# Pair numbers in the low one-hots, a fixed first item, 13 norms on ScalarE, results in four loads

**Trace summary.** One profiled execution on the slowest core, in us unless ns is written; L12 is line 12 of the kernel. 1 busy time (PEld: TensorE's weight loads), 2 busy tenths in 40 slices (PEclk: granted clock), 3 DMA queues, 4 the chain that ended last, 5 costly groups with the idle time before them and its releaser, 6 DMA issues.

```text
span 387.8 us, 7848 instructions
## 1 busy us (share of the span) xinstructions
PE 297.3 (77%) x2036; PEld 248.3 (64%) x2041; DVE 154.1 (40%) x494; ACT 186.0 (48%) x704; POOL 189.3 (49%) x245
## 2 busy tenths in 40 slices
PE   8886040499999998789999996771033999999993
PEld 6535030499999985556776764340032999999963
DVE  1894000111211122889999999960000111121204
ACT  2654010499978650344444644640013799785600
POOL 5037777005555560485687773077770045445520
PEclk9998755599999999999999998687565899999998
DMA  6926322146666616100000000153222456656247
GB/s 198 290 112 191 107 68 63 42 123 170 176 178 168 176 42 172 52 1 2 0 1 3 1 30 20 64 156 96 66 76 46 117 158 173 181 158 172 84 107 247
DMA packets 23558, 41.53 MB, mean 107 GB/s; under 512 B 4065, under 2 KB 6113, under 8 KB 23522
## 3 DMA queue, kind: packets, MB, share of 16 engines
q1 hardware_dynamic: 19426, 32.68, 30.0%
q0 software_dynamic: 4096, 8.40, 7.0%
HBM read 33.72 MB, written 7.34 MB: 106 GB/s over the span
## 4 chain that ended last, share of the span: by engine, by line
PE 51%; another core or an unknown queue 18%; DVE 17%; ACT 4%; issue 4%; POOL 3%; DMA 2%; SPq 1%; DVEq 0%; POOLq 0%; ACTq 0%
PE banks L1085 17%; PE banks L1076 17%; PE banks L1198 3%; DVE prod L931 2%; DVE local L935 2%; DVE lo_hot L764 2%; DMA y_back<-y_rows 2%; PE banks L995 2%; PE banks L1093 2%; PE banks L984 1%; PE banks L1174 1%; ACT h_act L567 1%; POOL kv L450 1%; PE banks L1116 1%
## 5 line engine op out<-in xcount | busy, mean ns | idle before, releaser
L1076 PE MATMUL banks<-rows_sb,w1b 128*128 x624 | 89.6, 290 | 38.5 <-issue 36.4
L427 POOL DMA_INDIRECT y_rows<-y_back,pair_row x64 | 62.2, 972 | 95.8 <-DVE y_back L870 88.8
L1076 PEld LDWEIGHTS banks<-rows_sb,w1b 128*128 128x128 f32 x624 | 82.0, 205 | 40.2 <-issue 40.0
L870 DVE SCALAR_TENSOR_TENSOR y_back<-banks,own_item,y_back 128x128 f32 x78 | 27.3, 351 | 193.3 <-PE banks L1085 103.7
L567 ACT ACTIVATE h_act<-banks,w1b 128x128 f32<-128x128 f32 x312 | 88.6, 386 | 13.1 <-PE banks L1076 13.0
L1085 PE MATMUL banks<-w,h_act 128*128 x624 | 85.6, 282 | 3.0 <-issue 2.7
L1085 PEld LDWEIGHTS banks<-w,h_act 128*128 128x128 f32 x624 | 79.0, 199 | 1.3 <-issue 1.3
L420 POOL DMA_INDIRECT y_back<-xn_rows,src_row x64 | 60.9, 951 | 34.2 <-issue 18.9
L558 ACT COPY rows_sb<-banks 128x128 f32<-128x128 f32 x64 | 17.5, 273 | 53.5 <-remote 35.9
L450 POOL TENSOR_TENSOR kv<-qk,vx 128x1024 f32<-128x1024 f32 x16 | 31.5, 1971 | 17.2 <-DVE qk L888 17.2
L1093 PE MATMUL banks<-ident,y_back 128*128 128x128 f32 x64 | 17.8, 289 | 25.0 <-ACT rows_sb L558 18.5
(11 more groups left out here) (201 smaller groups left out, 417.1 us busy)
## 6 DMA issues: line engine op xcount, KB each, us to landing
w1b<-in_W1b SPq DMA_DIRECT2D x78, 258.0 KB
y_back<-y_rows SPq DMA_DIRECT2D x16, 256.0 KB, 5.5
xn_rows<-rows_sb SPq DMA_DIRECT2D x8, 256.0 KB, 2.3
rows_sb<-in_x_T SPq DMA_DIRECT2D x4, 256.0 KB, 4.2
x<-in_x_tiles SPq DMA_DIRECT2D x4, 256.0 KB, 6.2
y_back<-xn_rows,src_row POOLq DMA_INDIRECT x64
y_rows<-y_back,pair_row POOLq DMA_INDIRECT x64
out<-x SPq DMA_DIRECT2D x4, 256.0 KB, 3.2
```

The costliest lines, as they stand in the source:

```text
L427: g.indirect_dma_start(out=y_rows[f][:, :], out_offset=bass.IndirectOffsetOnAxis(ap=pair_row[:, i:i + 1], axis=0), in_=xg[:, i, :], in_off ...
L870: v.scalar_tensor_tensor(out=total, in0=y_bank(r), scalar=own_item[:, bass.ds(i, 1)], in1=total, op0=ALU.mult, op1=ALU.add).then_inc(y_sb, 1)
L1076: last = mm(h_bank(r)[:, c * P:(c + 1) * P], w1b[:, q, c * P:(c + 1) * P], xgT[:, bass.ds(at[i][0], P)], start=True, stop=True)
```

**Timings so far.**

| what | value |
|---|---|
| median of three runs | 391.0 us (387.64 to 392.24) |
| profiled execution, its own time | 390.06 us |
| profiled execution, span | 387.8 us |
| granted TensorE clock, mean of the span | 0.887 |
| busy: PE, ACT, POOL, DVE | 297.3, 186.0, 189.3, 154.1 us |
| chain that ended last: PE, unknown queue, DVE | 51%, 18%, 17% |
| POOL gathers (L420), 64 in all | 60.9 us busy, 951 ns each |

**Reference program.**

```python
x = x + 0.5 * ffn(layernorm(x))      # layernorm: (x - mean) / sqrt(var + 1e-5)
x = x + attn(layernorm(x))
x = x + 0.5 * ffn(layernorm(x))

def ffn(x):                          # 8 experts, top 2 of 8 for each token, D = 128, DF = 512
    top_w, top_i = top_k(x @ Wg, 2)
    top_w = softmax(top_w)
    w = sum over k of one_hot(top_i[k], 8) * top_w[k]
    return sum over i of w[:, i] * (gelu(x @ W1[i] + b1[i]) @ W2[i] + b2[i])

def attn(x):                         # phi = elu + 1
    q, k, v = phi(x Wq' + bq), phi(x Wk' + bk), x Wv' + bv
    kv, ks = cumsum(k outer v), cumsum(k)
    return (q . kv) / (q . ks + 1e-6) Wo' + bo
```

**Modification.**

- The low one-hot is multiplied by the pair's number less 2048 (`pair_no`) where it is made, and the high one-hot stays 0 or 1. So the inverse gives the pair's row, and the token's row is that number shifted right by one; pairs now lie as (token, k). VectorE's two products with `token_no` go, one shift comes. Where ScalarE makes low one-hots (layer 1), it scales the high ones instead.
- In layer 0 the reciprocal root for the norms comes ahead of the high one-hots on VectorE, and ScalarE does 13 of 16 norms in place of 11.
- The first item is always expert 0's, its weights are loaded ahead of the routing, and TensorE begins it before it reads its table of places.
- In layer 1 GpSimd finds the gap of the two logits; in layer 0 ScalarE copies the first gathered tile before the gap's exponential.
- The results are loaded in four DMAs of both k, in place of eight of one k each. The groups of one-hots and the number of filler matmuls ahead of the experts change as well.

```diff
-    ACT_NORMS = 11
-    WARM_COUNTS, WARM_HOTS, WARM_INVERSE, WARM_EXPERTS, WARM_PREFIX = 8, 4, 4, 8, 8
+    ACT_NORMS = 13
+    WARM_COUNTS, WARM_HOTS, WARM_INVERSE, WARM_EXPERTS, WARM_PREFIX = 8, 4, 4, 4, 8
-    HOT_GROUPS = ((("v", 16, 24), ("v", 0, 8), ("v", 8, 16), ("v", 24, 32)),
-                  (("a", 22, 27), ("v", 0, 8), ("v", 8, 15), ("a", 27, 32), ("v", 15, 22)))
+    HOT_GROUPS = ((("v", 0, 8), ("v", 8, 16), ("v", 16, 23), ("v", 23, 29), ("v", 29, 32)),
+                  (("v", 0, 8), ("a", 24, 28), ("v", 8, 16), ("a", 28, 32), ("v", 16, 21), ("v", 21, 24)))
...
             for f in range(2):
+                at_least(sp, h_gelu, NS * f)
+                sp.dma_start(w1b[:, 0, :], W1b[0]).then_inc(w1b_in[0], 16)
...
-                for r in range(WEIGHTS):
+                for r in range(1, WEIGHTS):
                     stage(r, r)
...
                 for c in range(NC):
-                    for k in range(TOPK):
-                        sp.dma_start(y_back[:, k, c * CH:(c + 1) * CH, :],
-                                     back_rows[k, :, c * CH:(c + 1) * CH, :]).then_inc(y_loaded[k][c], 16)
+                    sp.dma_start(y_back[:, c * CH:(c + 1) * CH, :, :],
+                                 back_rows[:, c * CH:(c + 1) * CH, :, :]).then_inc(y_loaded[c], 16)
...
+            def gap_3():
+                pool.wait_ge(ranks_ready, 4)
+                both = logit[:, :, :].unsqueeze(1).to_broadcast([P, TOPK, NT, E])
+                g.tensor_tensor(won[:, :, :, :], is_rank[:, :, :, :], both, ALU.mult).then_inc(gap_step, 1)
+                pool.wait_ge(gap_step, 1)
+                g.tensor_tensor(won_4[:, :, :, :], won[:, :, :, 0:4], won[:, :, :, 4:8], ALU.add).then_inc(gap_step, 1)
+                pool.wait_ge(gap_step, 2)
+                g.tensor_tensor(won_2[:, :, :, :], won_4[:, :, :, 0:2], won_4[:, :, :, 2:4], ALU.add).then_inc(gap_step, 1)
+                pool.wait_ge(gap_step, 3)
+                g.tensor_tensor(top[:, :, :], won_2[:, :, :, 0], won_2[:, :, :, 1], ALU.add).then_inc(gap_step, 1)
+                pool.wait_ge(gap_step, 4)
+                g.tensor_tensor(gap[:, :], top[:, 1, :], top[:, 0, :], ALU.subtract).then_inc(gap_step, 1)
+                pool.wait_ge(gap_step, 5)
+                pool.wait_ge(ln3_ready, NC)
+                g.tensor_tensor(gap[:, :], gap[:, :], rstd_3[:, :], ALU.mult).then_inc(gap_ready, 1)
...
+                    act.wait_ge(hi_ready, TOPK * (f + 1))
+                    for q in range(a, b):
+                        ins = s.activation(hi_val[:, q - first, :], hi_hot[:, q, :], ACT.Copy, scale=pair_no[:, q:q + 1])
+                    ins.then_inc(val_ready, 1)
...
-                        ins = v.tensor_scalar(lo_hot[:, q, :], lane_no[:, :], lo_f[:, q:q + 1], None, ALU.is_equal)
+                        ins = v.tensor_scalar(lo_hot[:, q, :], lane_no[:, :], lo_f[:, q:q + 1], pair_no[:, q:q + 1],
+                                              ALU.is_equal, ALU.mult)
...
-                v.tensor_tensor(hi_val[:, half[1], 0, :], hi_val[:, half[1], 1, :], token_no[:, :, :],
-                                ALU.mult).then_inc(val_ready, 1)
-                v.tensor_tensor(hi_val[:, half[0], 0, :], hi_val[:, half[0], 1, :], token_no[:, :, :],
-                                ALU.mult).then_inc(val_ready, 1)
...
+                item(v.tensor_scalar(end_i[:, 0:1], end_i[:, 0:1], float(P), None, ALU.max))
...
-                v.tensor_copy(src_row[:, :], back_bank[:, 0:NL]).then_inc(table_ready, 1)
+                v.tensor_scalar(pair_row[:, :], back_bank, float(T), None, ALU.add).then_inc(pair_ready, 1)
+                dve.wait_ge(pair_ready, f + 1)
+                v.tensor_scalar(src_row[:, :], pair_row[:, :], 1, None, ALU.logical_shift_right).then_inc(table_ready, 1)
...
-                        n = 2 if q >= NT else 1
-                        last = mm(back_bank[:, 0:n * NL], lo_hot[:, q, :], hi_val[:, q, 0:n, :].rearrange("p a s -> p (a s)"),
+                        high = hi_hot[:, q, :] if who == "v" else hi_val[:, q - ACT_HOTS[1][0][0], :]
+                        last = mm(back_bank, lo_hot[:, q, :], high,
...
-                places(0)
+                pe.wait_ge(pair_ready, f + 1)
                 transposed_rows(0)
                 hidden(0)
                 transposed_rows(1)
+                pe.wait_ge(expert_w_ready, f + 1)
+                pe.wait_ge(tiles_ready, f + 1)
+                if f == 0:
+                    pe.wait_ge(w2_in, 16)
+                places(0)
```

More of the change, by code:

```diff
@@ L73, in macaron_kernel @@
     ACTS = 3
-    ITEM_STEPS = 21
+    ITEM_STEPS = 22
     assert D == P and NS % RING == 0 and WEIGHTS % RING == 0 and WEIGHTS % ACTS == 0 and T & (T - 1) == 0
@@ L99, in macaron_kernel @@
         lane_no = sb("lane_no", [P, P], F16)
-        token_no = sb("token_no", [P, NT, NL], F16)
+        pair_no = sb("pair_no", [P, KT])
         own_lane = sb("own_lane", [P, TOPK])
@@ L185, in macaron_kernel @@
         lo_hot = sb("lo_hot", [P, TOPK * NT, P], F16)
-        hi_val = sb("hi_val", [P, TOPK * NT, 2, NL], F16)
+        hi_hot = sb("hi_hot", [P, TOPK * NT, NL], F16)
+        hi_val = sb("hi_val", [P, TOPK * NT - ACT_HOTS[1][0][0], NL], F16)
+        won = sb("won", [P, TOPK, NT, E])
+        won_4 = sb("won_4", [P, TOPK, NT, E // 2])
+        won_2 = sb("won_2", [P, TOPK, NT, E // 4])
         pair_row = sb("pair_row", [P, NL], I32)
@@ L196, in macaron_kernel @@
         h_act = sb("h_act", [P, ACTS, DF])
-        y_back = sb("y_back", [P, TOPK, NT, P])
-        xg = y_back[:, :, :, :].rearrange("p k t d -> p (k t) d")
-        y_sum = y_back[:, :, :, :].rearrange("p k t d -> p (k t d)")
+        y_back = sb("y_back", [P, NT, TOPK, P])
+        xg = y_back[:, :, :, :].rearrange("p t k d -> p (t k) d")
+        y_sum = y_back[:, :, :, :].rearrange("p t k d -> p (t k d)")
         diag = sb("diag", [P, NT, P])
@@ L247, in macaron_kernel @@
             sem, ("att_var", "att_rstd", "ln3_root", "ln3_step", "ln3_ready"))
-        hi_ready = sem("hi_ready")
+        hi_ready, ranks_ready, gap_step = map(sem, ("hi_ready", "ranks_ready", "gap_step"))
         inter_ps = sem("inter_ps")
@@ L257, in macaron_kernel @@
         y_ps, y_sb = map(sem, ("y_ps", "y_sb"))
-        y_loaded = [[sem(f"y_loaded{k}_{c}") for c in range(NC)] for k in range(TOPK)]
+        y_loaded = [sem(f"y_loaded{c}") for c in range(NC)]
         xa_sb, xa_ps, xaT_sb, qkv_ps = map(sem, ("xa_sb", "xa_ps", "xaT_sb", "qkv_ps"))
@@ L294, in macaron_kernel @@
         count_bank = banks[:, 1, 0:E]
-        back_bank = banks[:, 0, 0:2 * NL]
+        back_bank = banks[:, 0, 0:NL]
         prefix_bank = banks[:, 0:3, 0:VE // 3 * P]
@@ L349, in _ @@
                 sp.wait_ge(scattered, 16 * NL * (f + 1))
-                back_rows = y_rows[f].rearrange("(k p t) d -> k p t d", k=TOPK, p=P)
+                back_rows = y_rows[f].rearrange("(p t k) d -> p t k d", k=TOPK, p=P)
                 for c in range(NC):
-                    for k in range(TOPK):
-                        sp.dma_start(y_back[:, k, c * CH:(c + 1) * CH, :],
-                                     back_rows[k, :, c * CH:(c + 1) * CH, :]).then_inc(y_loaded[k][c], 16)
+                    sp.dma_start(y_back[:, c * CH:(c + 1) * CH, :, :],
+                                 back_rows[:, c * CH:(c + 1) * CH, :, :]).then_inc(y_loaded[c], 16)
             out_v = out_d[0].rearrange("(t p) d -> p t d", p=P)
@@ L388, in _ @@
             g.iota(lane_no[:, :], pattern=[[1, P]], base=0, channel_multiplier=0, **flt).then_inc(consts, 1)
-            g.iota(token_no[:, :, :], pattern=[[1, NT], [0, NL]], base=0, channel_multiplier=NT, **flt).then_inc(consts, 1)
+            g.iota(pair_no[:, 0:NT], pattern=[[TOPK, NT]], base=-T, channel_multiplier=KT, **flt).then_inc(consts, 1)
+            g.iota(pair_no[:, NT:], pattern=[[TOPK, NT]], base=1 - T, channel_multiplier=KT, **flt).then_inc(consts, 1)
             g.iota(own_lane[:, :], pattern=[[P, TOPK]], base=0, channel_multiplier=1, **flt).then_inc(consts, 1)
@@ L506, in _ @@
             ln3_roots(NC - 1)
+            gap_3()
             ffn_moves(1)
@@ L548, in ffn @@
                 s.activation(warm[:, f, 0:1], tri[:, 0:1], ACT.Exp)
[L549 to L553, removed]
                 def rows(n):
@@ L559, in rows, with gap_weight @@
                     s.activation(y_sum[:, n * P:(n + 1) * P], ident[:, :], ACT.Copy, scale=0.0).then_inc(zeroed, 1)
+                def gap_weight():
+                    act.wait_ge(gap_ready, f + 1)
+                    s.activation(gap_exp[:, :], gap[:, :], ACT.Exp).then_inc(gap_exp_ready, 1)
+                    s.activation(warm[:, f, 1:2], tri[:, 0:1], ACT.Gelu_apprx_tanh)
+                base = NS * f
+                if f == 1:
+                    gap_weight()
+                rows(0)
+                if f == 0:
+                    gap_weight()
                 def step(i):
@@ L572, in weights @@
```

(61 more changed lines are left out.)

**Estimate beforehand.** Each expert stage was taken to be bound by the 32 gathers after its routing, so the first gather's start counts. Gains of 0.5 + 0.3 + 1.6 + 0.6 = 3.0 us take 391.0 to 388.0 us, range 383.0 to 391.8 us.

**Effect.** The kernel needs nearly the same time, 0.50% more.

| kernel | median | runs | ratio to the kernel before, 95% interval |
|---|---|---|---|
| before | 390.21 us | 42 | |
| changed | 391.66 us (389.77 to 400.68) | 42 | 1.0050 [1.0033, 1.0068] |

So by the ratio the change makes the kernel 0.5% slower, about 1.9 us (the two medians differ by 1.45 us), where 3 us of gain were forecast. The time lies just inside the stated range of 383.0 to 391.8 us, but on the slower side of the kernel before. The profiled execution of the changed kernel spans 389.4 us at a mean granted clock of 0.853 (before: 387.8 us at 0.887). Runs over 1.5% above the fastest of their kernel are left out of every ratio; the kernels with eight fillers alone and with a second scalar alone were profiled in such a run, its last mix at half of TensorE's clock, so of these two traces only what lies ahead of the last mix is read.

The account below looks back on a forecast made before the run.

Parts of the forecast that it names:

- first failed step: Results' loads in each layer: same bytes, twice the run length, half the issues; 0.8 us less waiting each, 1.6 us together.
- Second failed step: Layer 1, table's way: products go (0.8 us), two more low one-hots and a shift come (0.5 us); about 0.3 us gained.
- the gate: Layer 0: the first gather leaves on the stored norms while the table stays hidden; earlier norms gain about 0.5 us.
- the fixed way of the gathers: Both layers: first accumulation comes 45.3 us after the first gather's issue; gains inside are swallowed, only the gather's start counts.
- the loads at the end: Last combination, which waited 1.06 us on its load: 0.8 us of such waiting was to go.
- 0.6 us for fewer instructions ahead of VectorE's long wait in layer 1: Second expert stage: VectorE reaches its unexplained wait with fewer instructions behind it, put at 0.6 us gained.
- The rival of the forecast: Idle time before both layers' first accumulations depends on program layout; one wait lengthens by 5 us, giving about 393 us.

**Why the prediction was wrong.**

The forecast was 388.0 us, faster by 3.0 us; the kernel became slower by 0.5% [0.33%, 0.68%]. Two steps of it failed.

- **Main cause and first failed step: the four loads in layer 0, and TensorE's clock at attention's entry.** The forecast had the four loads save 0.8 us of waiting in each layer, and had no term for the clock. In layer 0 the loads do come sooner, between 150 and 154 us at 380 GB/s in place of 202, but nothing waited for them: ScalarE's first normed tile for attention starts 12.65 us after the last scatter before and 12.64 us after the change. TensorE only finishes its mixing sooner, waits 2.69 us for that tile, and its granted clock falls from 1.00 to 0.61 between 157 and 164 us. The way from the last scatter to the first prefix product of attention grows from 18.86 to 21.02 us: 2.16 us lost in place of 0.8 us gained. With eight filler matmuls in that gap, and five ahead of the last output, which changed nothing in the profile, the clock stayed at 1.00, the way took 18.79 us, and the changed kernel went from a ratio of 1.0050 [1.0033, 1.0068] to 0.9976 [0.9943, 1.0009]. Of the 2.9 us between the two, 2.2 us are this way; 0.7 us are not explained and are smaller than the intervals. The page "TensorE: Matmul & The Clock Gate" of the Trainium skill says, under "What's actually happening", that the throttled state is the default and that activity releases it; the trace agrees: idle first, 0.61 after it, 1.00 with the gap filled.
- **What empties TensorE is not the loads alone.** With eight loads put back the clock still fell, later and less (0.76, 20.26 us), and it fell in the kernel before with nothing but a second scalar of ones added to its low one-hots (0.58, 21.12 us). The kernel before stands near the edge as well. How often it falls there was not counted; with the same fillers it took 1.0006 [0.9969, 1.0043] of its time, so on average it loses little, 0.3% at most by the interval.
- **Second failed step: the price of the low one-hots.** The forecast took the products of VectorE off the table's way (0.8 us) and left each low one-hot at its old price. With a second scalar, eight of them take 1.86 us in place of 1.38 us, 0.06 us each; the 32 of layer 0 take 7.51 us in place of 5.83 us (1.94 + 1.86 + 1.63 + 2.08 and 1.77 + 1.38 + 2.68), 1.68 us more, where the two products had cost 0.83 us. A second scalar of ones, added to the low one-hots of the kernel before and nothing else, lengthened its way to the table in layer 1 by 1.32 us. Forecast were gathers 0.5 and 0.3 us earlier. At the same start of the input they leave 1.03 us later in layer 0 (11.17 us after the low bits in place of 10.14, in the variants of the changed kernel that keep these one-hots) and 1.18 us later in layer 1 (8.87 in place of 7.69). With the number put back into the high one-hots alone these ways took 10.08 and 8.09 us, and the kernel 391.63 us, a ratio of 1.0032 [0.9994, 1.0070]. On top of the fillers it brought the ratio to 0.9951 [0.9918, 0.9985], about 1.0 us more, which the intervals do not separate. So this is a second cause, shown on the way of the table and not in the time. By the traces it weighs as much as the first (1.03 + 1.18 us against 2.16 us); that the first is the larger one rests on the times, 2.9 us against 0.7 to 1.0 us, whose intervals overlap.
- **The same step, the gate.** The forecast had the table stay hidden behind the stored norms in layer 0, so that earlier norms would gain 0.5 us. The first gather is now released by the table, and the table had no slack to begin with: already in the profile before, the gather starts 0.89 us after the table's row, as it does in the changed one. With the number put back into the high one-hots alone and the earlier norms kept, it left 0.06 us earlier than before the change, not 0.5 us.
- **A term that was left out: the gap on GpSimd.** Beside GpSimd's new operations for the gap in layer 1 VectorE's product of the slots took 0.67 us in place of 0.42 us, and the way from its start to the copy of the low bits 1.51 us in place of 1.21 us. The page "SBUF — State Buffer" of the Trainium skill says, under "Who interferes with whom", that a VectorE instruction with two inputs in SBUF contends with a GpSimd instruction that reads SBUF; the row agrees, and no run tried it by itself.
- **Right: the fixed way of the gathers.** The forecast said that 45.3 us lie between the first gather and the first accumulation whatever comes between; the profiles of all nine kernels (the two above and seven variants of them) have 44.6 to 45.6 us in both layers, so the early first item brought nothing, as was said. What ends this wait is still not known.
- **Right: the loads at the end.** Forecast 0.8 us, measured 0.98 us (16.89 to 15.91 us), and 16.73 us with eight loads put back.
- **Not borne out: 0.6 us for fewer instructions ahead of VectorE's long wait in layer 1.** From the first gather to the first accumulation it was 45.31 us before and 44.60 us in the changed kernel's own profile, but 45.4 to 45.5 us in the profiles of the five kernels made from it.
- **The rival of the forecast**, that the unexplained wait depends on the program's layout and lengthens by 5 us, did not come: no profile of the nine kernels shows it longer than 45.6 us. The slower side came by the clock and the one-hots.

**What to carry to other kernels.**

Before a transfer is made faster, look at what waits for it: if nothing does, the engine that consumes it only idles sooner, and on TensorE an idle gap can cost the clock of the stretch behind it. A fused operation saves an instruction only where the fused one keeps its price; in a chain of dozens of small operations, read the price of one from the trace with the new operands before counting the gain. When a change shifts a start that a fixed wait hands on, compare profiles only at the same start of the input.

**What the runs showed that was not expected.**

- A second per-partition scalar on a 128 x 128 f16 comparison costs VectorE about 0.06 us in a row of such operations (1.38 to 1.86 us for eight), even where it multiplies by one (1.22 to 1.64 us for seven).
- The last logits of layer 0 ended at 12.12 us in five profiles and at 9.02 to 9.27 us in four, in kernels of both kinds: at 12.12 us in the kernel before, and at 9.27 us in the same kernel with eight fillers that run some 140 us later. So it is not the edits that part them. No program was profiled twice, so it is not shown that two executions of one program differ so.
- The same fall of the clock can come with eight loads (0.76 and 0.58) as with four (0.61 and 0.52), and eight fillers held it at 1.00 in all four profiles that had them.
- TensorE waits some 1.2 us ahead of the last output, too. After 1.25 and 1.26 us, in the profiles with eight fillers alone and with a second scalar alone, its clock fell to 0.50 within 3 us; after 1.15 to 1.25 us, in the changed kernel, in the one with the number in the high one-hots, in the one with eight loads and in the kernel before with eight fillers, it stayed at 1.00 until the last mix. What decides between the two is not shown.
